# fp32 products as three fp32r passes over hi and lo parts, in a fused attention and expert layer

### What does this kernel compute?

```python
def reference(...):
    x = L0_attn_hidden                                    # (4, 1024, 256) float32
    x = x + attn(_layernorm(x), Wq, Wk, Wv, Wo)           # 16 heads of 16, causal window of 64 keys
    x = x + ffn(_layernorm(x), ...)
    return x

def attn(hidden, ...):
    q, k, v = proj(hidden, Wq), proj(hidden, Wk), proj(hidden, Wv)
    scores = einsum('bhqd,bhkd->bhqk', q, k) * scale + bias
    out = einsum('bhqk,bhkd->bhqd', softmax(scores), v)
    return einsum('bsd,ed->bse', out.reshape(B, S, D), Wo)

def ffn(x, ...):                                          # 8 experts of 128, top 2, and a shared expert of 256
    scores = sigmoid(xf @ gate_w.T + lb_bias)
    topw, topi = top_k(scores, 2)                         # topw divided by its sum
    for e in range(E):
        m = topi == e
        wmean = (topw * m).sum() / max(m.sum(), 1)        # one weight for each expert
        out = out + where(m.any(-1)[:, None], _mlp(xf, expert[e]) * wmean, 0)
    return out + _mlp(x, shared)                          # _mlp: silu(x @ gw.T) * (x @ uw.T) @ dw.T
```

### What was edited?

The operands of the products become pairs of fp32r arrays: hi is a copy into fp32r, lo is the difference between the fp32 value and hi. `product` adds up hi x hi, hi x lo and lo x hi in three passes. ScalarE writes the hi parts and VectorE the lo parts, for the weights too, which are loaded as fp32 and split on chip. The expert and shared-expert weights are split during the attention sweep. `zT` now holds one group; each group's pair is stored to DRAM and read back for the shared expert. `shift_of` moves ahead of pv, to a place right behind the next scores, and on ScalarE the exponentials go ahead of the copy of pv. In the expert tiles the copy of the transposed rows moves from VectorE to ScalarE (the hi part), and VectorE writes the two lo parts.

```diff
-        yT = sb("yT", [P, KT, GT])
-        wA = sb("wA", [P, 4, KT, D])
-        wF = sb("wF", [P, E + NS, 6 * P])
+        yT = sb("yT", [P, 2, KT, GT], F32R)
+        wA = sb("wA", [P, 2, 4, KT, D], F32R)
+        wF = [sb(f"wF{a}", [P, E + NS, 6 * P], F32R) for a in range(2)]
...
-        oT = sb("oT", [P, 2, BPG, WIN])
+        oT = sb("oT", [P, 2, 2, BPG, WIN], F32R)
         z = sb("z", [P, GPB, TPG, ZR])
-        zT = sb("zT", [P, NG, KT, GT])
-        wG = sb("wG", [P, KT, E])
+        zT = sb("zT", [P, 2, KT, GT], F32R)
+        graw = sb("graw", [P, KT, E])
+        wG = sb("wG", [P, 2, KT, 2, E], F32R)
...
+        s_zt = [sem(f"zT_loaded_{i}") for i in range(5)]
+        zt_places = [flat.rearrange("p (a k c) -> p a k c", a=2, k=KT) for flat in (
+            wAflat[:, 2560:3584], yT[:, :, :, :].rearrange("p a k c -> p (a k c)"), wAflat[:, 1024:2048],
+            oT[:, :, :, :, :].rearrange("p a k b c -> p (a k b c)"), zT[:, :, :, :].rearrange("p a k c -> p (a k c)"))]
+        zt_order = [g % 2 for g in range(GA)] + [(g - GA) % 5 for g in range(GA, NG)]
+        zt_of = [(zt_places[n], s_zt[n], 16 * (zt_order[:g].count(n) + 1)) for g, n in enumerate(zt_order)]
+
...
-                eng.dma_start(wAflat[:, 0:1024], wqkvo[:, 0:1024]).then_inc(s_w, 16)
+                eng.dma_start(wraw[:, 0:1024], wqkvo[:, 0:1024]).then_inc(s_w, 16)
...
+                    after(eng, s_wFl, 2 * (w - 1))
+                    eng.dma_start(wraw_of[:, w % 2, :], wffn[:, weights_at(w), :]).then_inc(s_wf[w % 2], 16)
...
+                def store_zt(G):
+                    eng.wait_ge(s_zTl, G + 1)
+                    eng.wait_ge(s_zTh, G + 1)
+                    dst = zT_dram[G] if isinstance(G, int) else zT_dram[bass.ds(G, 1), :, :].rearrange("o p c -> p (o c)")
+                    eng.dma_start(dst, f(zT[:, :, :, :]).rearrange("p a k c -> p (a k c)")).then_inc(s_zst, 16)
...
+                    eng.wait_ge(s_S, BPG * NG)
+                    eng.wait_ge(s_zst, 32)
+                    for g in range(2):
+                        eng.dma_start(f(zt_of[g][0]), zT_dram[g].rearrange("p (a k c) -> p a k c", a=2, k=KT)
+                                      ).then_inc(zt_of[g][1], 16)
+                    store_zt(NG - 2)
+                    store_zt(NG - 1)
+                    eng.wait_ge(s_zst, 16 * NG)
...
+                def product(out, lhsT, rhs, start, stop, skip=False):
+
+                    for n, (a, b) in enumerate(((0, 0), (0, 1), (1, 0))):
+                        mm = eng.matmul(out, lhsT(a), rhs(b), start=start and n == 0,
+                                        stop=stop and n == 2, skip_group_check=skip)
+                    return mm
...
-                            mm = eng.matmul(bank(BANK_A)[:, m, :], wA[:, 0, k, m * P:(m + 1) * P], yT[:, k, :],
-                                            start=k == 0, stop=k == KT - 1)
+                            mm = product(bank(BANK_A)[:, m, :], lambda a: wA[:, a, 0, k, m * P:(m + 1) * P],
+                                         lambda b: yT[:, b, k, :], k == 0, k == KT - 1)
...
-                            mm = eng.matmul(bank(BANK_B)[:, t, :], oT[:, c, 2 * t:2 * t + 2, :].rearrange("p b q -> p (b q)"),
-                                            wA[:, 3, c, :], start=c == 0, stop=c == 1)
+                            mm = product(bank(BANK_B)[:, t, :], lambda a: oT[:, a, c, 2 * t:2 * t + 2, :].rearrange("p b q -> p (b q)"),
+                                         lambda b: wA[:, b, 3, c, :], c == 0, c == 1)
...
                             scores_of(b + 1, par2, n2, mask_first if first else window_mask)
+                        shift_of(b, g, n)
                         if n == 1:
                             eng.wait_ge(s_v, g + 1)
                         if old or n:
@@ -625,7 +677,6 @@
                         project = (q_of, k_of, v_of)[n] if ahead and n < BPG - 1 else None
                         if project:
                             project(g + 1, (0,), (0,))
-                        shift_of(b, g, n)
...
-                            mm = eng.matmul(bank(unit_banks[i % NU])[:, c, :], wF[:, E + e, (2 * k + c) * P:(2 * k + c + 1) * P],
-                                            zT[:, g, k, :], start=k == 0, stop=k == KT - 1)
+                            mm = product(bank(unit_banks[i % NU])[:, c, :],
+                                         lambda a: wF[a][:, E + e, (2 * k + c) * P:(2 * k + c + 1) * P],
+                                         lambda b: zt_of[g][0][:, b, k, :], k == 0, k == KT - 1)
...
-                        mm = eng.matmul(bank(2 + (g + GA) % 2)[:, t, :], hf[:, i % NU, t * P:(t + 1) * P],
-                                        wF[:, E + e, 4 * P:6 * P], start=e == 0 and t == 0, stop=e == NS - 1,
-                                        skip_group_check=True)
+                        mm = product(bank(2 + (g + GA) % 2)[:, t, :], lambda a: hh[:, i % NU, a, t * P:(t + 1) * P],
+                                     lambda b: wF[b][:, E + e, 4 * P:6 * P], e == 0 and t == 0, e == NS - 1, True)
...
-                        mm = eng.matmul(ps[:, m % 2, 0:2 * P], z1[:, m % 2, k * P:(k + 1) * P],
-                                        weights(e, 2 * k * P, 2 * (k + 1) * P), start=k == 0, stop=k == KT - 1)
+                        mm = product(ps[:, m % 2, 0:2 * P], lambda a: z1[:, m % 2, a, k * P:(k + 1) * P],
+                                     lambda b: weights(e, b, 2 * k * P, 2 * (k + 1) * P), k == 0, k == KT - 1)
...
-                    eng.matmul(ps[:, 2 + m % 2, 0:D], hT[:, m % 2, :], weights(e, 4 * P, 6 * P), start=True, stop=True
-                               ).then_inc(s_d1, 1)
+                    product(ps[:, 2 + m % 2, 0:D], lambda a: hT[:, m % 2, a, :],
+                            lambda b: weights(e, b, 4 * P, 6 * P), True, True).then_inc(s_d1, 1)
...
-                def oT_copy(b, n):
+                def oT_hi(b, n):

                     eng.wait_ge(s_oTp, b + 1)
-                    eng.copy(oT[:, :, n, :], o_T.rearrange("p (c q) -> p c q", c=2)).then_inc(s_oT, 1)
-
-                def zT_copy(G):
-                    copy_of(zT[:, G, :, :], BANK_B, s_zTp, s_zT, G)
+                    eng.copy(oT[:, 0, :, n, :], o_T.rearrange("p (c q) -> p c q", c=2)).then_inc(s_oTh, 1)
+
+                def zT_hi(G, stored):
+                    if stored:
+                        eng.wait_ge(s_zst, 16 * G)
+                    hi_of(zT[:, 0, :, :], BANK_B, s_zTp, s_zTh, G)
...
                         b = BPG * g + n
+                        exp_of(b, n, old == 0)
                         if old or n:
                             pv_copy(b - 1)
-                        exp_of(b, n, old == 0)
                         if n == 0 and ahead:
                             q_copy(g + 1)
                         if n == 0 and old >= 2:
...
+                        if n == 3 and 2 <= g < NW + 2:
+                            w = g - 2
+                            eng.wait_ge(s_wf[w % 2], 16 * (w // 2 + 1))
+                            eng.copy(wF[0][:, weights_at(w), :], wraw_of[:, w % 2, :]).then_inc(s_wFh, 1)
                         if n == 3 and ahead == 2:
-                            copy_of(yT[:, :, :], BANK_A, s_yTp, s_yT, g + 2)
+                            hi_of(yT[:, 0, :, :], BANK_A, s_yTp, s_yTh, g + 2)
                         if old or n:
                             if n in (1, 3) and old:
                                 eng.wait_ge(s_wo, TPG * (g - 1) + (n + 1) // 2)
...
+                    def weights_hi(w):
+                        eng.copy(wA[:, 0, w, :, :].rearrange("p k c -> p (k c)"),
+                                 wraw[:, w * 512:(w + 1) * 512]).then_inc(s_wA, 1)
...
+                def hidden_hi_of(i):
+                    eng.wait_ge(s_hf, i + 1)
+                    after(eng, s_yd, i - 2)
+                    eng.copy(hh[:, i % NU, 0, :], hf[:, i % NU, :]).then_inc(s_hh, 1)
+
+                    g = i // NS
+                    if i % NS == NS - 1:
+                        later_groups = [n for n in range(g + 1, NG) if zt_order[n] == zt_order[g]][:1]
+                        for n in later_groups:
+                            eng.dma_start(f(zt_of[n][0]), zT_dram[n].rearrange("p (a k c) -> p a k c", a=2, k=KT)
+                                          ).then_inc(zt_of[n][1], 16)
...
+                def rows_hi(t, q, m):
+                    eng.wait_ge(s_T, t + 1)
+                    after(eng, s_g1, t - 1)
+                    eng.copy(z1[:, m % 2, 0, :], ps[:, 4 + m % 2, 0:D]).then_inc(s_zh, 1)
...
-                def hidden_copy(t, q, m):
+                def hidden_hi(t, q, m):
                     eng.wait_ge(s_hT, t + 1)
                     after(eng, s_d1, t - 1)
-                    eng.copy(hT[:, m % 2, :], ps[:, 6 + m % 2, 0:P]).then_inc(s_hTc, 1)
+                    eng.copy(hT[:, m % 2, 0, :], ps[:, 6 + m % 2, 0:P]).then_inc(s_hTh, 1)
...
```

(118 more changed lines are left out.)

164 lines of the change are left out of this document (103 added, 61 removed).

### Where does the old version spend its time?

How to read it: one execution, slowest core, us unless ns; L and a number is a source line. 1 busy time by engine, 2 the same in 40 slices (tenths; PEclk the granted TensorE clock), 3 DMA queues, 4 the chain that set the end, 5 groups by cost and what they waited for, 6 DMA issues and landing times.

```text
span 617.3 us, 14456 instructions
## 1 busy us (share of the span) xinstructions
PE 556.8 (90%) x4969; PEld 417.3 (68%) x4969; DVE 353.2 (57%) x1084; ACT 289.1 (47%) x650; POOL 220.6 (36%) x384
## 2 busy tenths in 40 slices
PE   7799999989889889889888978898999999989995
PEld 4466766656566556556566655686888887768884
DVE  4556577667566567467565556368555554434444
ACT  3366665655545545546545533222555554451110
POOL 4000012343142242241340341752456565555630
PEclk9899999999989999899997988698999999999999
DMA  8400000210110211110100100116455554418743
GB/s 258 153 3 3 2 2 4 61 60 14 54 47 18 62 36 29 61 36 28 37 28 11 38 28 10 64 57 163 134 152 160 155 160 137 151 57 302 237 151 128
DMA packets 37863, 50.79 MB, mean 82 GB/s; under 512 B 9245, under 2 KB 28064, under 8 KB 37793
## 3 DMA queue, kind: packets, MB, share of 16 engines
q1 hardware_dynamic: 31264, 33.02, 17.9%
q0 software_dynamic: 6528, 16.86, 8.2%
HBM read 27.36 MB, written 23.27 MB: 82 GB/s over the span
## 4 chain that ended last, share of the span: by engine, by line
PE 72%; DVE 11%; another core or an unknown queue 6%; ACT 4%; issue 3%; DMA 2%; POOL 1%; DVEq 0%; SPq 0%; POOLq 0%
PE ps L774 10%; PE ps L694 7%; PE ps L525 6%; PE ps L491 5%; PE ps L791 5%; PE ps L511 5%; PE ps L576 5%; PE ps L704 4%; PE ps L501 4%; DVE rmax L997 4%; PE ps L554 3%; PE ps L562 3%; PE ps L766 3%; PE ps L536 2%
## 5 line engine op out<-in xcount | busy, mean ns | idle before, releaser
L997 DVE TRANSPOSE_TENSOR_REDUCE rmax<-ps 128x32 f32<-128x1024 f32 x64 | 79.5, 1242 | 63.4 <-PE ps L525 61.6
L459 POOL DMA_INDIRECT y_rows<-vm,dest x72 | 70.4, 978 | 63.8 <-issue 37.8
L367 POOL TENSOR_TENSOR rstd<-mv,epsb 128x2 f32<-128x2 f32 x32 | 6.3, 195 | 237.7 <-DVE mv L982 237.7
L868 ACT ACTIVATE probs<-ps 128x1024 f32<-128x1024 f32 x64 | 65.7, 1027 | 24.4 <-PE ps L541 24.4
L422 POOL DMA_INDIRECT z_slots<-z,slot x64 | 64.8, 1013 | 29.3 <-issue 18.0
L774 PE MATMUL ps<-wF,wA 128*128 x288 | 74.7, 382 | 0.7 <-DVE wA L1246 0.6
L525 PE MATMUL ps<-bd,kT 64*128 64x256 f32 x512 | 69.5, 393 | 0.0
L874 ACT COPY pvs<-ps 128x256 f32<-128x256 f32 x64 | 23.8, 373 | 86.0 <-remote 44.9
L694 PE MATMUL ps<-zT,wF 128*128 128x256 f32 x256 | 62.0, 387 | 0.6 <-ACT vm L957 0.6
L525 PEld LDWEIGHTS ps<-bd,kT 64*128 64x128 f32 x512 | 52.0, 199 | 5.9
L694 PEld LDWEIGHTS ps<-zT,wF 128*128 128x128 f32 x256 | 49.3, 194 | 7.8 <-ACT vm L957 1.0
(11 more groups left out here) (160 smaller groups left out, 1117.0 us busy)
## 6 DMA issues: line engine op xcount, KB each, us to landing
z<-z_slots SPq DMA_DIRECT2D x72, 129.0 KB
bd<-y_rows SPq DMA_DIRECT2D x8, 512.0 KB, 6.9
out<-xs SPq DMA_DIRECT2D x16, 256.0 KB, 3.7
wF<-wffn SPq DMA_DIRECT2D x10, 384.0 KB, 3.3
xs<-x SPq DMA_DIRECT2D x7, 512.0 KB, 6.6
shift<-negs SPq DMA_DIRECT2D x128, 2.0 KB
z<-y_rows SPq DMA_DIRECT2D x4, 512.0 KB, 6.5
probs<-y_rows SPq DMA_DIRECT2D x4, 512.0 KB, 7.3
```

The source lines that it names most:

```text
L459: eng.indirect_dma_start(y_rows, bass.IndirectOffsetOnAxis(ap=dest[:, m:m + 1], axis=0), yo[:, m, :], None, bounds_check=K * T - 1, oob_is ...
L868: eng.activation(probs[:, n % 2, :], S[n % 2].rearrange("p a c -> p (a c)"), ACT.Exp, scale=HD ** -0.5).then_inc(s_P, 1)
L997: eng.tensor_reduce(rmax[:, n % 2, 0:32], S[n % 2].rearrange("p a (c q) -> p (a c) q", q=32), AX.X, ALU.max, apply_transpose=True).then_in ...
```

### How long did it take before?

| what | value |
|---|---|
| time, median of 3 runs | 611.38 us (611.19 to 614.02) |
| the profiled execution: its time, and its span | 619.11 us, 617.3 us |
| granted TensorE clock, mean over the span | 0.965 of full speed |
| TensorE matmuls busy (PE) | 556.8 us, 90% |
| weight loads busy (PEld, beside PE) | 417.3 us, 68% |
| VectorE (DVE) busy | 353.2 us, 57% |
| ScalarE (ACT) busy | 289.1 us, 47% |
| GpSimd (POOL) busy | 220.6 us, 36% |
| chain that ended last: TensorE, VectorE, ScalarE, DMA | 72%, 11%, 4%, 2% |

### Faster or slower?

The kernel now needs 10.3% more time.

The kernel became slower: 677.37 us median against 614.16 us before it in the same runs, a ratio of 1.1035 (95% interval 1.0990 to 1.1079). The forecast was 571 us. The profiled execution took 679.9 us with a span of 678.1. The lines of the page after: the span, the engines' busy time and share, the chain that ended last, and two groups of instructions (busy us, mean ns; then idle us before them and its releaser).

What follows compares the result with a forecast made beforehand. TensorE was taken to bound the kernel almost everywhere, with ScalarE bounding the changed expert tiles. From 611 us, savings of 17 (attention), 15 (shared-expert units) and 8 (tiles) gave 571 us, 542 to 602 in 8 of 10 cases.

Steps and rivals of the forecast that it cites:

- each fp32 product would get 0.10 us cheaper on TensorE: Products of 256 columns: three fp32r passes, 0.33 us together, replace two fp32 instructions of 0.43 us together.
- a shared-expert unit has no wait of its own for the new copies: Shared-expert units: 192 products save 19 us; only z reloads, 4 us, were subtracted, with nothing for waits on copies.
- work taken from TensorE comes off the end of attention: Attention: 256 cheaper products save 26 us, of which 17 remain after some 9 us taken back.
- ScalarE's operations bound a tile: Expert tiles: four ScalarE operations total 1.48 us without gaps; 1.52 us expected against 1.63, over 72 tiles 8 us saved.
- 15 us to gain: The 32 shared-expert units: 19 us saved on 192 products, less 4 us for z reloads.
- a longer chain of copies: Attention, smaller risk: hi on ScalarE then lo on VectorE uncovers waits, 0.1 us in each of 64 blocks; no chance given.
- The price of a pass: TensorE: one fp32r pass of 256 columns takes 0.11 us, half an fp32 instruction.
- The strongest rival: All 664 products: a pass costs 0.216 us, adding some 143 us, about 754 us; slower overall had 0.13.
- The z pairs read back from DRAM: Shared-expert units: z reloads beside the result rows in the tail may take back 4 us.
- less 9 for new waits: Attention: VectorE's lo parts, the weight split at the start (3 us) and the earlier-awaited maxima take back some 9 us.
- The early subtraction of the maxima: Attention: maxima awaited a pv and part of a projection earlier (0.58 + 0.63 us), within the 9 us taken back.
- 0.3 as the sum had it for TensorE: Expert tiles: each tile loses 0.3 us of TensorE's work.

### Why was the prediction wrong?

It was that each fp32 product would get 0.10 us cheaper on TensorE, that the stages bounded by TensorE would keep most of that, and that the kernel would go from 611 to 571 us. It took 677.37 us against 614.16, 63 us more. Three steps of that sum failed: that a shared-expert unit has no wait of its own for the new copies, that work taken from TensorE comes off the end of attention, and that ScalarE's operations bound a tile.

**The main cause is the order of ScalarE's queue in the shared-expert units.** The prediction took a unit to be bound by TensorE, with 15 us to gain; a longer chain of copies it named as a risk for attention alone, and in the sum of the shared-expert units that wait stands at nothing. But the change puts two steps, hi on ScalarE and lo on VectorE, between the hidden rows and the down products, and it queues the hi cast of unit i behind the SiLU of unit i+2. That SiLU waits for the gate and up products which TensorE runs immediately ahead of the down products of unit i. So TensorE finishes them, and then stands still for the SiLU, the cast and the subtraction: 1.22 us in a unit of 3.62. Over the whole kernel TensorE waited 40.4 us for these lo parts, against 1.4 us for the hidden rows before the change. With the cast put ahead of that SiLU, and with it the z read that ScalarE issues right behind the cast, the kernel took 635.31 us beside 616.09 before: about 44 of the 63 us were gone, and the tail came to 60.6 instead of 90.7 us. With the read alone moved ahead the tail stayed at 92.3 us. ScalarE runs its instructions in program order, as this trace shows by its 2.94 us of idle time ahead of the SiLU with the cast's input ready. By the Trainium skill, "TensorE: Matmul & The Clock Gate", section "Architectural detail: the array is 16× 32×32, not 1× 128×128", ACT and DVE are strict FIFO; the trace agrees.

**The price of a pass was right.** It was set at 0.11 us and measured 0.12 (six passes in 0.71 us), 0.36 us for a product instead of 0.43. The strongest rival, a pass as dear as an fp32 instruction (0.216 us), did not come.

**The z pairs read back from DRAM were a wrong suspect for the tail.** The prediction gave them 4 us there. In the tail's chain of waits from 588 to 632 us no read stands, only ScalarE's issuing of the reads with 3.8%, and issued earlier by themselves they left the tail as long as it was. They did show ahead of the tiles, with waits of 3.7, 3.7 and 5.1 us; issued earlier alone, they shortened that stretch by 1.7 us and the kernel by 4.5 (by the medians), while the hi and lo parts of the hidden rows went from 7.0% to 10.9% of the chain there.

**Attention: the step that failed was that work taken from TensorE comes off the end.** The sum counted 26 us of work, less 9 for new waits, as 17 us of gain. At 0.12 us a pass the work is 256 x 0.07 = 18 us, and the sweep ended 1.1 us later. With two of three passes left out, 61 us of TensorE's work, it ended only 14.6 us earlier, and the chain of waits then ran 165 us over VectorE and 105 over TensorE. So TensorE's products alone no longer bound the sweep: VectorE's work lies close behind them. With nearly all of VectorE's lo parts left out the sweep ended 6.2 us earlier; as traces with the same sweep differ by up to 3.7 us, some 2.5 of these are clear. The early subtraction of the maxima, counted as a cost, was no cost: put back to its old place, with the old order of ScalarE's exponentials and pv copy, the kernel was 70.0 us over the one before instead of 63.2, though the trace shows only 3.2 us of that in attention.

Where the rest went is open. The prediction read the chain before as one matmul group behind another and left out its holes, in which ScalarE and VectorE stand with their inputs ready: ten before the change with 36.6 us on the chain from 25 to 385 us, ten after it with 23.4. Nineteen of the twenty end 1.0 to 1.2 us after GpSimd has issued the last scatter of a group's rows, about 6 us after the first where all four are in the trace. That points to the scatters, but no run left these out, so that what makes the holes is not shown. Besides, the mean granted clock from 25 to 385 us fell from 0.96 to 0.93. In one place, 2.3 us after a wait of 0.87 us, eight score instructions took 1.65 us instead of 0.86, with a granted clock of 0.83 from 218 to 221 us and 0.61 from 221 to 224: there TensorE ran in part at the lower of its clock's two levels (1.2 GHz).

**Tiles: the wrong bound.** The prediction took ScalarE's four operations as the bound, 1.52 us a tile, 8 us gained. The stage lost 9 us, 134.1 against 124.9. With most of the lo parts left out it took 134.9 us, and with ScalarE's added operation taken away as well 136.6, no less than with the change. With two of three passes left out it took 131.5, but there the granted clock had fallen from 0.98 to 0.74. Leaving out every second scatter of result rows brought it to 116.6. So the scatter holds the tiles, by GpSimd's issue or by its transfers, which this does not separate. With half of the scatters TensorE, busy for 78.78 of 80 us, sets a pace of 80 / 52 = 1.54 us a tile, 0.09 below the 1.63 of before and not 0.3 as the sum had it for TensorE; that 1.54 is close to the forecast's 1.52 is luck, since the forecast took it from ScalarE, which was busy for 61 of the 80 us. In the kernel before, TensorE let one scatter go every 1.63 us; that the even spacing hid the scatter's limit is argued, as no run spaced them so under the change. Why GpSimd's scatters get slower, 1.8 us on average, when TensorE no longer spaces them was not found.

With the cast ahead of the SiLU and the reads issued earlier the kernel still stood 17.2 us over the one before; in that trace the tiles have 11.0 us of it, the units ahead of the tiles 7.6, attention 0.7, and the tail gives back 3.6.

### What carries over to other kernels?

When a change puts a copy on an engine between two steps, look at what stands ahead of that copy in the engine's program and what that waits for: a queue that runs in order turns the wait of unit i+2 into a wait of unit i. Work that is taken from the busiest engine counts only as far as no other pace lies close behind: drop most of that work in a trial and see whether the stage moves, as here 61 us of passes moved 14.6, and read the granted clock of the trial too, which here fell to 0.74 in the tiles. A steady period may be set by one engine and lie close to another's limit; then freeing the first gains nothing, as with the scatters here.

### What did the runs show of the hardware that was not expected?

VectorE's subtraction of two operands in SBUF (128 x 256) takes 0.43 us alone and 1.50 us beside GpSimd's additions in the tail, seen in the run with the cast ahead of the SiLU:

```profile
590.47 3.01 POOL L508 TENSOR_TENSOR bd<-bd 128x512 f32<-128x512 f32 x2 [1.39 <-DMA bd<-y_rows]
590.82 1.51 DVE L1301 TENSOR_TENSOR hh<-vt,hh 128x256 fp32r<-128x256 f32 x1
```

The first line holds two additions of GpSimd (128 x 512), one behind the other. In the shared-expert units of that run's tail the subtractions that overlap with no instruction of GpSimd take 0.42 to 0.43 us, and the four that overlap for 1.2 us or more take 1.50 to 1.51. The Trainium skill, "SBUF — State Buffer", section "Terms", says that the two engines share one port pair and that the loser is blocked for the whole instruction; the longer time agrees with that. As long as GpSimd was adding, a unit of the tail took about 2.65 us, and 2.15 later; VectorE's other operations stand on the chain there too, so that the share of the longer subtraction is not separated.
